# Score and max matmuls of attention as four 32-column matmuls each, TensorE's program unrolled over two units

## The edit

Each score matmul and each half of a max slot is issued as four matmuls of 32 columns of weights, each to its own 32 partitions of the bank; the semaphore is raised by the last. TensorE's loop, which covered two steps with addresses computed in registers, now covers two units (eight steps); in it the addresses are numbers, and only the semaphore counts come from registers. The first and the last unit stand outside the loop.

```diff
+STRIPS = P // 32
+STEPS_PER_UNIT = S // QC
...
+                def strips(out, cols, rows, lhs, at, rhs, rhs_at):
+                    for s in range(STRIPS):
+                        mm = nc.tensor.matmul(out[32 * s:32 * s + 32, cols:cols + QC], lhs[0:rows, at + 32 * s:at + 32 * s + 32],
+                                              rhs[0:rows, rhs_at:rhs_at + QC], start=True, stop=True)
+                    return mm
+                def keys_of(step):
+                    return step // STEPS_PER_UNIT % 2 * ROW
+                def queries_of(step):
+                    return keys_of(step) + step % STEPS_PER_UNIT * QC
-                def max_slot(b, kb, n):
+                def max_slot(step, n):
                     for i in range(2):
-                        mm = nc.tensor.matmul(mbank[n % 2][:, i * 512:(i + 1) * 512],
-                                              qst[0:K_MAX, bass.ds(b + (h * S + qt * P), P)],
-                                              kst[0:K_MAX, bass.ds(kb + i * 512, 512)], start=True, stop=True)
+                        mm = strips(mbank[n % 2], i * QC, K_MAX, qst, queries_of(step) + h * S + qt * P,
+                                    kst, keys_of(step) + h * S + half * 1024 + i * QC)
                     mm.then_inc(mscore, 1)
...
-                            nc.tensor.matmul(ring[n % 3][:], kst[0:K_ALL, bass.ds(keys + (h * S + g * P), P)],
-                                             qst[0:K_ALL, bass.ds(queries + h * S, QC)],
-                                             start=True, stop=True).then_inc(score, 1)
+                            strips(ring[n % 3], 0, K_ALL, kst, keys_of(at) + h * S + g * P,
+                                   qst, queries_of(at) + h * S).then_inc(score, 1)
...
-                over_steps(pe, step_body)
+                for k in range(STEPS_PER_UNIT):
+                    step_body(counts(0), k)
+                with pe.Fori(0, (UNITS - 2) // 2) as pair:
+                    base = [held(pe, reg, value, TICKS * STEPS) for reg, value in zip(regs, counts(2 * pair + 1))]
+                    pe.get_value_cache().nocache = True
+                    for k in range(2 * STEPS_PER_UNIT):
+                        step_body(base, k)
                     pe.get_value_cache().nocache = False
+                for k in range(STEPS_PER_UNIT):
+                    step_body(counts(UNITS - 1), k)
```

More of the change, by code:

```diff
@@ L539, in _ @@
             def _(pe):
-                def max_slot(b, kb, n):
+                def strips(out, cols, rows, lhs, at, rhs, rhs_at):
[8 more added lines that the diff above has]
+                def max_slot(step, n):
                     qt, h, half = n // (2 * HG), n // 2 % HG, n % 2
-                    kb = kb + (h * S + half * 1024)
                     for i in range(2):
-                        mm = nc.tensor.matmul(mbank[n % 2][:, i * 512:(i + 1) * 512],
-                                              qst[0:K_MAX, bass.ds(b + (h * S + qt * P), P)],
-                                              kst[0:K_MAX, bass.ds(kb + i * 512, 512)], start=True, stop=True)
+                        mm = strips(mbank[n % 2], i * QC, K_MAX, qst, queries_of(step) + h * S + qt * P,
+                                    kst, keys_of(step) + h * S + half * 1024 + i * QC)
                     mm.then_inc(mscore, 1)
@@ L556, in max_transposes, with pv_group @@
                     mm.then_inc(m_tr, 1)
-                def pv_group(exps, step, j, g):
+                def pv_group(exps, j, g):
                     pe.wait_ge(exped, exps + HG * (g + 1))
@@ L583, in _ @@
                         pe.wait_ge(mslot, n - 1)
-                    max_slot(0, 0, n)
+                    max_slot(0, n)
                 max_transposes(0, RING_AT["maxt", 0] % 3)
@@ L588, in _, with step_body @@
                     pe.wait_ge(mslot, SLOTS + n - 1)
[L589 to L609, removed]
+                    max_slot(1, n)
+                regs = registers(pe, "pe_base", 4)
+                def step_body(base, k):
+                    step, exps, slots_done, loads = base
+                    j, i = k % 2, k % STEPS_PER_UNIT
+                    first = isinstance(step, int) and step + k == 0
+                    last = isinstance(step, int) and step + k == STEPS - 1
+                    no_second = isinstance(step, int) and step + k >= STEPS - 2
+                    at = k + (step if isinstance(step, int) else STEPS_PER_UNIT)
+                    step, exps, slots_done = step + k, exps + TICKS * k, slots_done + SLOTS * k
+                    loads = loads + UNIT_LOADS * (k // STEPS_PER_UNIT)
+                    pe.wait_ge(m_rows, 16 * step + 16)
                     for g in range(KT):
-                        if g == MAX_GROUPS and not no_second and not (isinstance(it, int) and unit(it + 1) == 0):
+                        if g == MAX_GROUPS and i == 2 and not no_second:
                             pe.wait_ge(loaded, loads)
@@ L622, in step_body @@
                                 pe.wait_ge(ctx_copied, step)
-                                for i in range(QT):
-                                    mm = nc.tensor.transpose(ring[n % 3][:, i * P:(i + 1) * P],
-                                                             ctxT[:, i * P:(i + 1) * P], keep["ident"][:])
+                                for c in range(QT):
+                                    mm = nc.tensor.transpose(ring[n % 3][:, c * P:(c + 1) * P],
+                                                             ctxT[:, c * P:(c + 1) * P], keep["ident"][:])
                                 mm.then_inc(ctx_tr, 1)
@@ L629, in step_body @@
                                 ring_free(n, step, exps, first)
-                            nc.tensor.matmul(ring[n % 3][:], kst[0:K_ALL, bass.ds(keys + (h * S + g * P), P)],
-                                             qst[0:K_ALL, bass.ds(queries + h * S, QC)],
-                                             start=True, stop=True).then_inc(score, 1)
[L633 to L640, removed]
+                            strips(ring[n % 3], 0, K_ALL, kst, keys_of(at) + h * S + g * P,
+                                   qst, queries_of(at) + h * S).then_inc(score, 1)
+                            if t == 1:
                                 pe.wait_ge(ones_ready, step + 1)
@@ L643, in step_body @@
                                 pe.wait_ge(v_ready, step + 1)
[L644 to L650, removed]
                             if h % 2 == 0:
@@ L654, in step_body @@
                                     pe.wait_ge(mslot, slots_done + (SLOTS + slot - 1))
-                                    max_slot(queries1, keys1, slot)
+                                    max_slot(at + 1, slot)
                                 elif slot >= SLOTS and not no_second:
                                     pe.wait_ge(mslot, slots_done + (SLOTS + slot - 1))
-                                    max_slot(queries2, keys2, slot - SLOTS)
+                                    max_slot(at + 2, slot - SLOTS)
                         if g:
@@ L661, in step_body, with counts @@
                                 pe.wait_ge(ctx_copied, step)
-                            pv_group(exps, step, j, g - 1)
+                            pv_group(exps, j, g - 1)
                         elif not first:
-                            pv_group(exps - TICKS, step, 1 - j, KT - 1)
+                            pv_group(exps - TICKS, 1 - j, KT - 1)
+                def counts(unit):
+                    return STEPS_PER_UNIT * unit, TICKS * STEPS_PER_UNIT * unit, SLOTS * STEPS_PER_UNIT * unit, UNIT_LOADS * (unit + 1)
+                for k in range(STEPS_PER_UNIT):
[5 more added lines that the diff above has]
+                        step_body(base, k)
                     pe.get_value_cache().nocache = False
-                over_steps(pe, step_body)
-                pv_group(TICKS * (STEPS - 1), STEPS - 1, 1, KT - 1)
+                for k in range(STEPS_PER_UNIT):
+                    step_body(counts(UNITS - 1), k)
+                pv_group(TICKS * (STEPS - 1), 1, KT - 1)
                 n = RING_AT["ctx", 0]
```

## What the kernel has to compute

```python
scores = jnp.einsum('bhqd,bhkd->bhqk', q, k) * scale + bias[None]
attn = jax.nn.softmax(scores, axis=-1)
ctx = jnp.einsum('bhqk,bhkd->bhqd', attn, v)
x = layernorm(x + ctx.reshape(B, S, E) @ Wo + bo)
h = silu(fp4_linear(x, w_gate)) * fp4_linear(x, w_up)
x = layernorm(x + fp4_linear(h, w_down))
```

## Baseline

| what | value |
|---|---|
| median of 3 runs | 3869.35 us (3868.48 to 3870.16) |
| profiled execution, its own time | 3868.8 us |
| span of the profile | 3867.0 us |
| TensorE matmul busy, instructions | 3795.1 us (98%), 20140 |
| TensorE weight loads busy, instructions | 1462.0 us (38%), 20140 |
| VectorE busy | 3167.7 us (82%) |
| ScalarE busy | 2653.3 us (69%) |
| GpSimd busy | 577.0 us (15%) |
| instructions in all | 77222 |

### Profiler output for the unedited kernel

How to read it: one execution, slowest core, us unless ns; L and a number is a source line. 1 busy time by engine, 2 the same in 40 slices (tenths; PEclk the granted TensorE clock), 3 DMA queues, 4 the chain that set the end, 5 groups by cost and what they waited for, 6 DMA issues and landing times. The chain is left out here.

```text
span 3867.0 us, 77222 instructions
## 1 busy us (share of the span) xinstructions
PE 3795.1 (98%) x20140; PEld 1462.0 (38%) x20140; DVE 3167.7 (82%) x3808; ACT 2653.3 (69%) x4945; POOL 577.0 (15%) x843
## 2 busy tenths in 40 slices
PE   9889999999999999999999999999999998999998
PEld 5513333333333333333333333333333324777776
DVE  7778888888888888888888888888888855888887
ACT  5537777777777777777777777777777773443333
POOL 0000000000000000000000000000000004777776
PEclk9969999999999999999999999999999999999999
DMA  8730202020202020201102020202020001111110
GB/s 208 185 57 4 37 3 36 4 36 3 36 3 36 3 36 3 36 18 23 27 12 36 3 36 3 36 3 36 3 38 3 3 3 42 39 40 40 41 41 25
DMA packets 103373, 123.90 MB, mean 32 GB/s; under 512 B 42604, under 2 KB 95492, under 8 KB 100252
## 3 DMA queue, kind: packets, MB, share of 16 engines
q1 hardware_dynamic: 103334, 123.41, 16.1%
HBM read 80.91 MB, written 41.94 MB: 32 GB/s over the span
## 5 line engine op out<-in xcount | busy, mean ns | idle before, releaser
L715 DVE TENSOR_REDUCE slot_max<-max_bank 128x1 f32<-128x1024 f32 x2048 | 2416.7, 1219 | 488.9 <-PE max_bank L545 488.8
L704 ACT ACTIVATE probs<-ring 128x512 f32<-128x512 f32 x4096 | 2235.3, 598 | 645.6 <-PE ring L630 590.1
L630 PE MATMUL ring<-q_stack,k_stack 104*128 (+1 forms) x4096 | 1407.8, 382 | 6.4 <-ACT probs L704 6.1
L545 PE MATMUL max_bank<-k_stack,q_stack 102*128 (+1 forms) x4096 | 1238.3, 383 | 27.0 <-DMA k_stack<-k_parts 21.6
L561 PE MATMUL pv_bank<-probs,v_step 128*32 128x512 f32 x8192 | 1091.0, 605 | 0.1
L630 PEld LDWEIGHTS ring<-q_stack,k_stack 104*128 (+1 forms) x4096 | 392.7, 96 | 1247.9 <-issue 843.1
L545 PEld LDWEIGHTS max_bank<-k_stack,q_stack 102*128 (+1 forms) x4096 | 398.0, 98 | 416.6 <-DVE slot_max L715 37.4
L526 POOL TENSOR_TENSOR v_step<-ones 128x64 f32<-128x64 f32 x64 | 19.4, 303 | 2854.6 <-PE pv_bank L561 2854.6
L936 PE MATMUL gu_bank<-gate_up_T,xqT 128*128 128x352 f32 x1024 | 329.1, 465 | 1.6 <-ACT xqT L1028 1.5
L561 PEld LDWEIGHTS pv_bank<-probs,v_step 128*32 128x32 f32 x8192 | 161.1, 108 | 401.5 <-ACT probs L704 365.7
L936 PEld LDWEIGHTS gu_bank<-gate_up_T,xqT 128*128 128x128 f32 x1024 | 185.7, 191 | 98.1 <-ACT xqT L1028 13.5
(11 more groups left out here) (100 smaller groups left out, 2013.5 us busy)
## 6 DMA issues: line engine op xcount, KB each, us to landing
k_stack<-k_parts SPq DMA_DIRECT2D x96, 256.0 KB
q_parts<-parts_q SPq DMA_DIRECT2D x64, 192.0 KB, 2.9
k_parts<-parts_k SPq DMA_DIRECT2D x64, 192.0 KB, 3.1
q_stack<-q_parts SPq DMA_DIRECT2D x15, 768.0 KB
xT<-in_xT SPq DMA_DIRECT2D x16, 512.0 KB, 3.7
context<-ctxn SPq DMA_DIRECT2D x64, 128.0 KB, 2.0
ctx_in<-context SPq DMA_DIRECT2D x64, 128.0 KB, 2.1
x_in<-in_x SPq DMA_DIRECT2D x64, 128.0 KB, 2.1
```

The lines of the kernel that those rows point to most:

```text
L545: mm = nc.tensor.matmul(mbank[n % 2][:, i * 512:(i + 1) * 512], qst[0:K_MAX, bass.ds(b + (h * S + qt * P), P)], kst[0:K_MAX, bass.ds(kb + ...
L630: nc.tensor.matmul(ring[n % 3][:], kst[0:K_ALL, bass.ds(keys + (h * S + g * P), P)], qst[0:K_ALL, bass.ds(queries + h * S, QC)], start=Tru ...
L704: nc.scalar.activation(probs[:, t % (2 * HG), :], ring[RING_AT["score", t] % 3][:], ACT.Exp).then_inc(exped, 1)
L715: nc.vector.tensor_reduce(smax[:, n:n + 1], mbank[n % 2][:], axis=AX.X, op=ALU.max).then_inc(mslot, 1)
```

## Timing with the edit

The edit saved 2.6% of the run time.

| | before | after |
|---|---|---|
| median | 3868.91 us (3867.76 to 3870.16, 4 runs) | 3769.29 us (3756.59 to 3774.97, 4 runs) |
| ratio, 95% interval | | 0.9738 (0.9726 to 0.975) |
| span of the profiled execution | 3867.0 us | 3766.0 us |
| instructions in all | 77222 | 117960 |
| TensorE matmuls | 20140 | 44716 |

The kernel is 2.6% faster, by 99.6 us. All of it lies in attention. The rows of the PV line, of the kernel before and of the changed one, end with the start of the first and the last PV matmul: both begin at about 256 us, and the last starts 99.8 us earlier.

A forecast was written before the change was run, and what follows sets the result against it. The prediction took TensorE to bound attention. Seam savings of 0.19 us less 0.06 us for extra instructions, times 1024 groups, took 133 us off 3869: about 3735 us, range 3630 to 3960.

The forecast's parts named there:

- TensorE bounds attention: In attention, TensorE is busy from 420 to 2900 us; time taken off it comes off the end, down to VectorE's floor.
- Two seams, 0.09 us ahead of PV and 0.10 us behind it, go because weight loads run ahead: Around PV in each group: with everything in strips, loads run ahead across the kinds, so most of 0.19 us goes.
- 0.06 us a group allowed for four times the instructions: On TensorE, 64 array instructions replace 16 a group; an allowance of 0.06 us a group for their unproven starting cost.
- Unrolling only takes register work off the queue: On TensorE's queue, fixed addresses only remove register work, which nothing showed to be waited for; no time counted.
- The sum: Over attention's 1024 groups: (0.19 - 0.06) us each, 133 us off 3869, giving about 3735 us.
- The way to a slower kernel: TensorE cannot issue so densely: at 35 ns an instruction, a 3.14 us group, about 4180 us; chance of slower 0.32.

## Afterwards

### Why the prediction was right in its total and wrong in two of its terms

The main cause of the gain from 3868.9 to 3769.3 us is shown: 32-column matmuls throughout take away the seams, the extra time where TensorE changed between full-width and 32-column matmuls around PV. A group of four ticks (four scores, four max matmuls, one PV) fell from 2.84 to 2.60 us. With max matmuls full width and only scores in strips (32-column matmuls), a group with four changes took 3.03 us and the kernel 4132.4 us against 3868.5 before; with the same unrolled program and all of them full width it took 3902.7 us and 2.83 us a group.

- **TensorE bounds attention: right.** Its time off a group came off the end. VectorE and ScalarE still wait for it: in 1000 us of the changed kernel they are idle for 135.8 and 199.6 us.
- **Two seams, 0.09 us ahead of PV and 0.10 us behind it, go because weight loads run ahead: right, and slightly more.** A change between scores in strips and full-width max matmuls cost 0.10 to 0.12 us. Before, the full-width weight load after PV began with its own matmul; in strips it begins 0.43 us ahead, during PV's second pass. PV starts 0.22 us after the last score instead of 0.31, and the next score 0.43 us after PV's second pass instead of 0.55. The Trainium skill, page "TensorEngine Tiling (Array Packing)", section Key Properties, states that changing the tiling mode, and not just the tile, drains TensorE. These traces agree in that a change costs time, 0.10 to 0.12 us, and that the weight load at a change does not run ahead; whether a drain is what takes that time they do not show.
- **0.06 us a group allowed for four times the instructions: mis-sized, it is nothing.** Quartets, four 32-column matmuls for one full-width matmul, follow each other every 0.217 us, as full matmuls did every 0.219. PV takes 0.86 us up to the next score, 0.43 for each of its two passes, where the first pass alone took 0.45 before. So the net gain was 0.24 us a group, 246 us in all, and not the forecast 0.13 us and 133 us.
- **Unrolling only takes register work off the queue: this step failed.** It missed the code. The loop before needed next to no code packets while it ran (21 in the whole kernel); the unrolled one loads 368, one every 7.9 us in attention. At each unit's start the bulk loads of q and k fill the DMA engines, the packets come late (a gap of 14.0 us at one of the stops), TensorE stands still for up to 5.7 us, and the granted clock falls: 0.89 between 1330 and 1345 us, full speed (2.4 GHz) on both sides. With the loads after the second unit cut to 64 columns and the same code, the kernel took 3653.8 us: the collision costs 115.5 us by the medians, 108.6 us between the two profiled executions. The stops between 420 and 2800 us sum to 89.5 us in the changed kernel and to 16.6 us with the short loads, 73 us of that. The lowered clock after the stops takes another part: from the first PV matmul to the last the trace has it at half (1.2 GHz) for 88.7 us, with TensorE at work in 73.8 of them, and with the short loads for 23.9 and 23.0 us. Half of the work time at the lower level is lost, by estimate 37 against 11 us, or some 25 us. About 10 us stay open.
- **The sum.** 246 gained, 115.5 given back to the collision, 31 left over: 99.6 measured. The six stops that stay with short loads (16.6 us) and the lowered clock behind them (the 11 us) are most of the 31. That the forecast of 133 lay near the 99.6 was luck: two errors nearly cancelled, a gain taken for too small by 113 us, and a cost of 146 us not seen.
- **The way to a slower kernel did not come about** in steady running. It had TensorE take 35 ns for each array instruction; the eight of a quartet, four weight loads and four matmuls, take 0.217 us, 27 ns each.

The Trainium skill, page "Runtime: NRT & Kernel Launch", section Instruction fetch mechanics, states that code comes in blocks of 16 KiB, fetched ahead while the engine runs, that crossing a block costs little and is mostly hidden, and that a taken branch out of the window stalls. The traces agree on the size (6.03 MB in 368 packets), and the number and place of the six stops that stayed with short loads fit the branch. On "mostly hidden" the measurement decides: it holds here while the DMA engines are free (no stop but those six with the short loads), and not behind the bulk loads.

### What to carry to other kernels

If a TensorE-bound loop mixes 32-column and full-width matmuls, count its changes of kind from the starts in the timeline; here issuing the full-width ones as quartets cost no matmul time and took each change away, while doing it for only some of them can add changes. Where the program is unrolled for this, add up its code packets and see what else the DMA engines carry at those times: in this kernel gaps of up to 9.6 us between code packets passed without a stop, and the gap of 14.0 us behind the bulk loads did not. With half as many packets, in the unrolled kernel with full-width matmuls, the same loads stopped nothing half-way through the loop. Splitting the loads over the unit is the natural next step here; neither that nor 32-column matmuls in the loop of two steps was tried.

### What the runs showed of the hardware

Four 32-column matmuls over 512 bfloat16 columns, each into its own 32 partitions, took together as long as one full-width matmul: 0.217 us against 0.219. Within the quartets TensorE kept up 27 ns for each array instruction, eight quartets in a row. In the changed kernel a code packet came every 7.9 us; gaps of up to 9.6 us did not stop it, and a gap of 14.0 us went with a stop of 4.3 us. Behind that stop the granted clock was at half, and two quartets took 0.86 us instead of 0.43. None of the 27 stops counted there is put down by the profile to a semaphore: a wait named "issue" on a long program is worth a look at the instruction queue.
